# Mixture-of-experts turns of 32 rows in four column strips of TensorE, with a reordered layer loop

**Trace summary.** One profiled execution on the slowest core, in us unless ns is written; L12 is line 12 of the kernel. 1 busy time (PEld: TensorE's weight loads), 2 busy tenths in 40 slices (PEclk: granted clock), 3 DMA queues, 4 the chain that ended last, 5 costly groups with the idle time before them and its releaser, 6 DMA issues.

```text
span 1341.5 us, 19663 instructions
## 1 busy us (share of the span) xinstructions
PE 1240.2 (92%) x7386; PEld 964.5 (72%) x7386; DVE 841.2 (63%) x1244; ACT 690.1 (51%) x992; POOL 46.8 (3%) x14
## 2 busy tenths in 40 slices
PE   5999999999898999899989998967999999999998
PEld 4875678756786788677967796746667676677675
DVE  4318931188487777777777776774665555665555
ACT  4223752147576447644755575523555554565553
POOL 2200012000400000000000000000000000000000
PEclk9999999999998999899999998986999999999999
DMA  7000030000471446145523542425778887788787
GB/s 290 2 0 1 2 127 0 1 1 2 145 272 64 151 163 227 63 156 174 209 86 136 197 183 94 155 107 208 294 301 342 291 327 295 287 332 324 301 317 262
DMA packets 33273, 231.08 MB, mean 172 GB/s; under 512 B 4176, under 2 KB 4688, under 8 KB 5456
## 3 DMA queue, kind: packets, MB, share of 16 engines
q1 hardware_dynamic: 33232, 230.51, 45.8%
HBM read 229.97 MB, written 0.52 MB: 172 GB/s over the span
## 4 chain that ended last, share of the span: by engine, by line
PE 73%; DVE 12%; ACT 7%; issue 5%; DMA 2%; SPq 0%; DVEq 0%; ACTq 0%
PE bank L76 17%; PE bank L78 16%; PE bank L77 16%; PE bank L1637 10%; PE bank L572 5%; DVE w_lo L94 3%; PE bank L597 3%; ACT w_hi L85 3%; ACT p_lay L834 2%; PE bank L620 2%; PE bank L1599 2%; DVE s_own L503 2%; PE bank L1155 1%; DMA raw<-w_stream 1%; DVE raw L503 1%
## 5 line engine op out<-in xcount | busy, mean ns | idle before, releaser
L94 DVE TENSOR_TENSOR w_lo<-raw,w_hi 128x2048 fp32r<-128x2048 f32 x74 | 170.6, 2306 | 50.6 <-ACT w_hi L85 50.4
L85 ACT ACTIVATE w_hi<-raw 128x2048 fp32r<-128x2048 f32 x78 | 149.4, 1920 | 71.1 <-PE bank L78 70.9
L1350 DVE TENSOR_TENSOR w_lo<-raw,w_hi 128x2048 fp32r<-128x2048 f32 x60 | 137.4, 2291 | 70.7 <-ACT w_hi L1343 70.7
L1343 ACT ACTIVATE w_hi<-raw 128x2048 fp32r<-128x2048 f32 x60 | 115.1, 1918 | 111.6 <-DMA raw<-w_stream 110.7
L1637 PE MATMUL bank<-raw_down,hidden_T 128*128 128x512 f32 x320 | 142.2, 592 | 0.0
L76 PE MATMUL bank<-w_hi,xg_hi 128*128 128x512 f32 x324 | 135.4, 418 | 1.6 <-issue 0.8
L78 PE MATMUL bank<-w_hi,xg_lo 128*128 128x512 f32 x324 | 128.3, 396 | 0.0
L77 PE MATMUL bank<-w_lo,xg_hi 128*128 128x512 f32 x324 | 128.1, 395 | 0.0
L76 PE MATMUL bank<-hT_hi,w_hi 128*128 128x256 f32 x384 | 110.6, 288 | 2.4 <-DVE hT_lo L918 2.4
L78 PE MATMUL bank<-hT_hi,w_lo 128*128 128x256 f32 x384 | 109.7, 286 | 0.0
L77 PE MATMUL bank<-hT_lo,w_hi 128*128 128x256 f32 x384 | 109.6, 286 | 0.0
(11 more groups left out here) (242 smaller groups left out, 2629.3 us busy)
## 6 DMA issues: line engine op xcount, KB each, us to landing
raw<-w_stream SPq DMA_DIRECT2D x135, 1024.0 KB, 5.2
raw_down<-w_stream SPq DMA_DIRECT2D x44, 1024.0 KB, 4.8
raw_up<-w_stream SPq DMA_DIRECT2D x21, 1024.0 KB, 8.8
raw<-ctx_t SPq DMA_DIRECT2D x8, 1024.0 KB, 6.7
rows<-layer_rows SPq DMA_DIRECT2D x4, 1280.0 KB, 6.6
raw<-w_cross SPq DMA_DIRECT2D x4, 1024.0 KB, 6.3
v_all<-mask SPq DMA_DIRECT2D x1, 1024.0 KB, 6.9
x_res<-x SPq DMA_DIRECT2D x1, 512.0 KB, 3.5
```

Source lines behind the costliest of these rows:

```text
L85: act.activation(dst[:].rearrange("p k n -> p (k n)"), m.raw[:, s % RING, :], ACT.Copy).then_inc(m.hi_done[s % RING], 1)
L94: eng.tensor_tensor(l_[:].rearrange("p k n -> p (k n)"), m.raw[:, s % RING, :], h[:].rearrange("p k n -> p (k n)").bitcast(F32), ALU.subtr ...
L1343: act.activation(m.up_hi[s][:].rearrange("p k n -> p (k n)"), m.up_raw[s], ACT.Copy).then_inc(m.up_hi_done[s], 1)
L1350: dve.tensor_tensor(m.up_lo[s][:].rearrange("p k n -> p (k n)"), m.up_raw[s], m.up_hi[s][:].rearrange("p k n -> p (k n)").bitcast(F32), AL ...
```

**Old kernel.**

- median of three runs: 1343.55 us (1338.7 to 1345.37)
- the profiled execution: own time, span: 1343.32 us, 1341.5 us
- PE busy: 1240.2 us, 92% of the span
- DVE, ACT busy: 841.2 us (63%), 690.1 us (51%)
- DMA: 231.08 MB, mean 172 GB/s
- chain that ended last: PE 73%, DVE 12%, ACT 7%, issue 5%, DMA 2%
- DVE builds the first `pick` of the expert stage: at 919.1 us
- 950 to 1300 us: PE busy 49.8 to 50 us in each 50 us, granted clock 1.00, 289 to 322 GB/s

**Computes.**

```python
E, TOPK, D, F = 8, 2, 512, 2048          # 256 tokens, 512 assignments
weights, selected = jax.lax.top_k(inputs @ gate_kernel, TOPK)
weights = softmax(weights)
# every assignment (token, expert e):
layer_3 = (silu(x @ w0[e]) * (x @ w1[e])) @ wo[e]     # w0, w1: 512x2048, wo: 2048x512
out = sum over the two assignments of weights * layer_3
x = x + out
```

**Patch.** Expert stage: a turn has at most 32 rows of one expert, and as many turns go to an expert as its rows need (at least one). The 32 gathered rows (`xg`, in plain f32) are the stationary operand in each of four column strips of TensorE, and strip s multiplies them with piece s of the matrix, so that the four 512-column pieces of `w0` (then `w1`) run side by side and end in the four quarters of the partitions of one PSUM bank. The down projection does the same with the four row blocks of `wo`; the scatter's `pick_T`, with the slots repeated in the four quarters, also adds up the four parts. No piece is split, all twelve pieces of an expert have a buffer of their own, and an expert's pieces are loaded once, each as soon as the last turn of the expert before has used that buffer. The scatter and the add of a turn are done in the next turn.

Layers: ACT and DVE split the weight units 9 and 10, and the units of FF2, at other points of their order; PE's order of scores, values, transposes and feed-forward blocks is moved about; in the layer norm one subtract-and-multiply is issued while ACT takes the root.

```diff
-EXTRA = (B * P * 2 - 1) // (P + 1)
+STRIPS = 4
+SLOTS = P // STRIPS
+EXTRA = (B * P * 2 - 1) // SLOTS
...
 def sp_moe(sp, m):
...
-        for k in range(UP_RING, N_UP + 2):
-            up(k)
-        down(0)
...
+    with sp.Fori(0, E - 1) as e:
+        last = sp.value_load(m.last_turn[0:1, bass.ds(e + 1, 1)], min_val=0, max_val=E + EXTRA - 1)
+        for k in range(EU):
+            if k < STRIPS * UP_GROUPS:
+                sp.wait_ge(m.up_mm, last * UP_GROUPS + (k // STRIPS + 1))
+            else:
+                sp.wait_ge(m.down_mm, last + 1)
+            sp.dma_start(m.piece[k].rearrange("p k n -> p (k n)"), m.dram["w_stream"][
+                bass.ds(e * EU + (L * LU + EU + k), 1)].rearrange("a p n -> (a p) n")).then_inc(m.piece_loaded[k], 16)
...
 def pe_moe(pe, m):
...
+        def up(group):
+            for s in range(STRIPS):
+                loaded(STRIPS * group + s)
             for k in range(KT):
...
+                for s in range(STRIPS):
+                    last = pe.matmul(m.bank[group][strip(s), :], m.xg[:, k, :], m.piece[STRIPS * group + s][:, k, :],
+                                     start=k == 0, stop=k == KT - 1, tile_position=(0, s * SLOTS))
+            last.then_inc(m.up_mm, 1)
+
+        pe.wait_ge(m.xg_done, i + 1)
+        up(0)
+        scatter(i)
         for b in range(B):
...
+        up(1)
+        pe.wait_ge(m.acc_done, i * B + B)
         gather(i + 1)
...
+        for k in range(KT):
+            for s in range(STRIPS):
+                last = pe.matmul(m.bank[Y_BANK][strip(s), :],
+                                 m.hidden_T[:, k * P + s * SLOTS:k * P + (s + 1) * SLOTS],
+                                 m.piece[STRIPS * UP_GROUPS + s][:, k, :], start=k == 0, stop=k == KT - 1,
+                                 tile_position=(0, s * SLOTS))
+        last.then_inc(m.down_mm, 1)
+    scatter(n)
...
-def ln_scale(dve, m, step, src, t, n):
+def ln_scale(dve, m, step, src, t, n, meanwhile=None):
...
+    if meanwhile is not None:
+        step.done(meanwhile())
     dve.wait_ge(m.ln_rooted, (n - 1) * B + t + 1)
...
+        hidden_by_feature(4)
+        hidden_by_feature(5)
         hidden_turned(0)
         hidden_turned(1)
-        for f in range(FF1_TOK, FF1_OUTS):
-            hidden_by_feature(f)
-        pe.wait_ge(m.relu_done, i * FF1_OUTS + FF1_TOK)
+        hidden_by_feature(6)
+        hidden_by_feature(7)
```

More of the change, by code:

```diff
@@ L40 @@
 EU = 12
-E_ORDER = [("w0", 0), ("w1", 0), ("w0", 1), ("w1", 1), ("w0", 2), ("w1", 2), ("wo", 0), ("w0", 3),
-           ("w1", 3), ("wo", 1), ("wo", 2), ("wo", 3)]
+E_ORDER = [(name, q) for name in ("w0", "w1", "wo") for q in range(4)]
 assert LU % RING == 0 and EU % RING == 0 and S_LAYER % RING == 0 and S_MOE % RING == 0
@@ L54, in wait_unit @@
     eng.wait_ge(sem[s % RING], (iteration * (per // RING) + nth(s)) * each)
+SLOT_BUFFERS = [(k, part) for k in (1, 2, 0) for part in (0, 1)]
 class Memory:
@@ L151, in build_program @@
         common_memory(m)
-        with ExitStack() as m.ctx:
[L153 to L160, removed]
+        with ExitStack() as slots:
+            m.ctx = slots
+            slot_memory(m, SLOT_BUFFERS[:4])
+            with ExitStack() as m.ctx:
+                cross_memory(m)
+            m.ctx = slots
+            slot_memory(m, SLOT_BUFFERS[4:])
+            with ExitStack() as m.ctx:
+                layer_memory(m)
+        with ExitStack() as m.ctx:
+            moe_memory(m)
         block = ctx.enter_context(nc.Block())
@@ L188, in _, with slot_memory @@
             pe_moe(pe, m)
+def slot_memory(m, buffers):
+    for k, part in buffers:
+        (m.w_hi, m.w_lo)[part][k] = m.sb(f"{('w_hi', 'w_lo')[part]}{k}", [P, KT, CHUNK], F32R)
 def common_memory(m):
+    m.w_hi, m.w_lo = [None] * RING, [None] * RING
     m.raw = m.sb("raw", [P, RING, KT * CHUNK])
-    m.w_hi = [None] + [m.sb(f"w_hi{i}", [P, KT, CHUNK], F32R) for i in range(1, RING)]
-    m.w_lo = [None] + [m.sb(f"w_lo{i}", [P, KT, CHUNK], F32R) for i in range(1, RING)]
     m.loaded = m.slot_sems("loaded")
@@ L716, with hidden_place @@
 FF1_TOK_ORDER = ((0, 0), (1, 0), (0, 1), (1, 1))
+FF2_UNIT_AT = (1, 3, 6, 7)
+FF1_ORDER = (4, 5, 0, 1, 2, 3, 6, 7)
+def hidden_place(f):
+    return FF1_ORDER.index(f) + 1
 def layer_memory(m):
@@ L852, in act_layers @@
         exps(1)
+        exps(2)
         values(0)
-        for g in range(2, 6):
-            exps(g)
+        exps(3)
+        unit(9)
+        exps(4)
+        exps(5)
+        transposed(1)
+        exps(6)
         values(1)
-        exps(6)
-        transposed(1)
         exps(7)
@@ L883, in act_layers @@
         unit(13)
[L884 to L887, removed]
+        for p, f in enumerate(FF1_ORDER):
+            act.wait_ge(m.ff1_mm, i * FF1_OUTS + p + 1)
+            if p >= 2:
+                act.wait_ge(m.ff_lo_done, i * FF1_OUTS + p - 1)
             for t in range(2):
-                last = act.activation(m.ff_t[:, f % 2, t * B * P:(t + 1) * B * P], pairs(m.bank[FF1_BANKS[f]])[:, t, :],
+                last = act.activation(m.ff_t[:, p % 2, t * B * P:(t + 1) * B * P], pairs(m.bank[FF1_BANKS[f]])[:, t, :],
                                       ACT.Relu, bias=m.ff1_bias_sb[:, bass.ds(i, 1), 2 * f + t])
             last.then_inc(m.relu_done, 1)
-            if f % 2:
-                unit(14 + f // 2)
+            if p in FF2_UNIT_AT:
+                unit(U_FF2 + FF2_UNIT_AT.index(p))
         unit(18)
@@ L976, in dve_layers @@
         values(0)
-        for g in range(0, SG, 2):
-            if g == 4:
-                values(1)
+        for g in range(4):
             maxima(g)
[L981 to L991, removed]
+        normed(0)
+        normed(1)
+        unit(8)
+        normed(2)
+        values(1)
+        normed(3)
+        maxima(4)
+        maxima(5)
+        transposed(0)
+        maxima(6)
+        maxima(7)
+        normed(4)
+        normed(5)
+        transposed(2)
+        normed(6)
         vector_lo(0)
         transposed(4)
+        normed(7)
         vector_lo(1)
@@ L1158, in values @@
             last.then_inc(m.lpv_mm, 1)
[L1160 to L1165, removed]
+        value_rows(0, 0)
+        for g in range(4):
+            scores(g)
+        value_rows(0, 1)
+        value_rows(1, 0)
+        scores(4)
+        scores(5)
+        transposed(0)
+        scores(6)
+        scores(7)
+        transposed(1)
+        value_rows(1, 1)
         for g in range(SG):
-            if g + 1 < SG:
-                transposed(g + 1)
             values(g)
+            if g + 2 < SG:
+                transposed(g + 2)
         def normed_by_feature(b):
@@ L1244, in pe_layers @@
                 last.then_inc(m.ff2_part, 1)
-EXTRA = (B * P * 2 - 1) // (P + 1)
+STRIPS = 4
+SLOTS = P // STRIPS
+EXTRA = (B * P * 2 - 1) // SLOTS
 TURNS = E + EXTRA + 1
[L1256 to L1261, removed]
+UP_GROUPS = 2
+XG_BANK, TURN_BANK, Y_BANK, OUT_BANKS = 6, 4, 5, (6, 7)
 BELOW_ALL = -3e38
+OVER_SLOTS = [RING + 2 * (k % RING) + part for k, part in SLOT_BUFFERS]
 def moe_memory(m):
+    over_slots = {k: m.sb(f"piece{k}", [P, KT, CHUNK]) for k in OVER_SLOTS}
     m.xn_tok = m.sb("xn_tok", [P, B, D])
-    m.xn_hi = m.sb("xn_hi", [P, B, D], F32R)
-    m.xn_lo = m.sb("xn_lo", [P, B, D], F32R)
     m.xn_T = m.sb("xn_T", [P, KT, B * P])
@@ L1299, in moe_memory @@
-    m.n_crowded = m.sb("n_crowded", [P, 1])
+    m.slot_at = m.sb("slot_at", [P, P])
+    m.lower = m.sb("lower", [P, E + 1, E])
+    m.over = m.sb("over", [P, E])
+    m.over_below = m.sb("over_below", [P, E + 1, E])
+    m.started = m.sb("started", [P, E + 1])
+    m.first_turn = m.sb("first_turn", [P, E + 1])
+    m.reached = m.sb("reached", [P, TURNS, E + 1])
+    m.belongs = m.sb("belongs", [P, TURNS, E])
+    m.turn_first = m.sb("turn_first", [P, TURNS, E])
+    m.turn_base = m.sb("turn_base", [P, TURNS])
@@ L1305, in moe_memory @@
[L1305 to L1312, removed]
@@ L1321, in moe_memory @@
+    m.silu = m.sb("silu", [P, CHUNK])
+    m.hidden = m.sb("hidden", [P, CHUNK])
+    m.hidden_T = m.sb("hidden_T", [P, CHUNK])
     m.y_hi = m.sb("y_hi", [P, D], F32R)
     m.y_lo = m.sb("y_lo", [P, D], F32R)
-    (m.xn2_ready, m.xn2_hi, m.xn2_lo, m.xn2_mm, m.xn2_T, m.logit_mm, m.gap_done, m.gap_exp_done,
-     m.routed_done, m.rank_mm, m.n_ready, m.pick_done, m.gather_mm, m.xg_hi_done, m.xg_lo_done,
+    own = [m.sb(f"piece{k}", [P, KT, CHUNK]) for k in range(3 * RING, EU)]
+    m.piece = ([m.raw[:, k, :].rearrange("p (k n) -> p k n", k=KT) for k in range(RING)]
+               + [over_slots[k][:] for k in range(RING, 3 * RING)] + [w[:] for w in own])
@@ L1325, in moe_memory @@
+    m.piece_loaded = m.loaded + m.sems(" ".join(f"piece_loaded{k}" for k in range(RING, EU)))
+    (m.xn2_ready, m.xn2_mm, m.xn2_T, m.logit_mm, m.gap_done, m.gap_exp_done,
+     m.routed_done, m.rank_mm, m.n_ready, m.pick_done, m.gather_mm, m.xg_done,
      m.pickT_mm, m.pickT_done, m.up_mm, m.silu_done, m.hidden_done, m.hiddenT_mm, m.hidden_T_done,
```

(208 more changed lines are left out.)

190 lines of the change are left out of this document (47 added, 143 removed).

**Outcome.** The edit saved 3.7% of the run time.

The changed kernel took 1293.08 us (median of four runs, 1291.18 to 1295.2), the kernel before 1344.44 us beside it: a ratio of 0.9627, 95% interval 0.9596 to 0.9658. That is 51.4 us less, where 15 less had been forecast.

What follows compares the result with a forecast made beforehand. TensorE was taken to set the end of the expert stage. Expert stage plus 3 us, layer splits minus 13, layer norm minus 5 gave -15 us: 1330 us, range 1285 to 1385, chances 0.50 faster, 0.14 same, 0.36 slower.

Steps and rivals of the forecast that it cites:

- The layer term: Four layers: weight splits moved behind what they hold up save 13 us, the layer norm's overlap 5 us.
- the expert stage, put 3 us longer: Expert stage, first turn to end: 423 us against 420 before, so it hardly moves.
- one piece of the chain per layer: Layers: one chain piece of 1.93 + 1.31 us goes per layer, 13 us in four.
- The layer norm's overlap: Layer norm: the subtraction under the root's wait gives perhaps 0.3 us sixteen times, 5 us.
- A turn's length: Expert stage: strip groups 10.3 us, scatter, transposes and gather 3.3, PSUM copy waits 1.4; a turn of 15 us.
- their number: Expert stage: estimated 20 turns, 16 full ones from 512 assignments and about four for part-filled last turns.
- The forecast's way to a slower kernel: Expert stage: 22 turns of 16 us, low clock kept through most first turns, 1388 us; chance of slower 0.36.
- The four-strip groups: Expert stage matmuls: 16 of 512 columns in four strips should take 3.44 us.
- The price of loading into one set of buffers: Expert changes: 29.5 us load spread over first turns; one-turn experts 31 us each, others 44 for two turns.
- 12 for the low clock behind the gaps: Expert stage: after load gaps of some 7 us, down projection and next turn partly cost double, 12 us.

**Why the forecast had the direction and missed the size.**

The main cause of the 51.4 us is the new order inside the layers' attention. Putting back that order alone made the kernel take 1319.8 us instead of 1293.1, and the four layers 29.7 us longer. The expert stage, the larger part of the edit, is worth about 14 us: with the layers as before and only the experts changed the kernel took 1327.2 us against 1341.1. In the traces the four layers went from 524.0 to 488.0 us, and the stretch from the first `pick` to the end from 422.4 to 413.3.

**The layer term was the step that failed: 18 us forecast, 36 measured.** It makes 18 of the 36 us by which the forecast fell short; 12 more are the expert stage, put 3 us longer and 9 shorter by the traces, and 5 are the routing and the stretch ahead of the layers, put at nothing. Within the layers the forecast took one piece of the chain per layer, a weight split of 1.93 + 1.31 us, as what the reordering removes, 13 us in four. The new attention order is worth 29.7. The larger price stood in the trace of the kernel before, among PE's waits in one layer:

```profile
PE bank L1155 <- DVE pT_lay L967: 5.2, 1, 5.2
```

PE had done the last scores and the first two transposes and waited for DVE to copy the transposed probabilities. DVE in turn was held by maxima, normalisations that waited for ACT's exps, and a 2.28 us weight split, as its timeline of the kernel before shows:

```profile
550.16 0.18 DVE L957 RECIPROCAL inv_lay<-sum_lay 128x4 f32<-128x4 f32 x1 [0.49 <-ACT p_lay L834]
...
550.99 2.28 DVE L94 TENSOR_TENSOR w_lo<-raw,w_hi 128x2048 fp32r<-128x2048 f32 x1
...
553.99 0.68 DVE L967 COPY pT_lay<-bank 128x512 f32<-128x512 f32 x1
```

The change does four groups of maxima ahead, transposes two groups ahead of the values, and does the split later. Over four layers the wait was 20.7 us and is 0.2 us or less in a layer now. And the wait had a second price: in the 6.4 us behind it in the second layer the granted clock was 0.52 (1.00 is 2.4 GHz), and groups of matmuls came at 1.05 us instead of 0.59. That was so for four to six groups a layer and cost 8.5 us in four layers. Together that is about 29 us, against 29.7 by which the attention order changed the layers. Moving only the two weight splits in the kernel before took 8.6 us off the whole, 12.3 off the layers: the wait in the second layer fell from 5.17 to 2.95 us and the slow stretch behind it from six groups to three. What each of the other moves in the attention is worth was not tested. The forecast charged the low clock to the waits of the new expert stage but not to the waits that the old layers already had.

**The layer norm's overlap was sized about right for one norm; its share of the total is not shown.** Issuing the subtraction under the root was put at 0.3 us sixteen times, 5 us. In the traces the time from the addition that feeds a layer norm to the norm's last step fell from 3.54 us (439.64 to 443.18) to 3.18 (430.01 to 433.19), 0.36 us. What it brought to the kernel was not separated from the new feed-forward order: together they are 4.9 us of the layers, and a wait of PE for `p_lay` in the feed-forward part, 5.4 us in four layers, went with them.

**A turn's length was right, and so, in part by luck, was their number.** Forecast were 20 turns of 15 us; there are 20, of 15.14 us at full clock. The number was an estimate of how the rows fall on the experts: two experts with a single turn were assumed and four are there, and the first expert has five turns. The forecast's way to a slower kernel, 1388 us with 22 turns of 16 us, was given without its terms and lies just outside the forecast's own range; it did not come about. The four-strip groups were put at 3.44 us and take 3.43 to 3.64. The Trainium skill, in "TensorEngine Tiling (Array Packing)", section "When to Use Tiling", gives 4x column tiling for a stationary operand of 32 columns; the trace agrees, 16 matmuls in the time of four.

**The price of loading into one set of buffers was too high, and one cost was not foreseen.** The forecast charged 114 us for the seven expert changes (102 for first turns of 29 to 31 us, spread over the load, and 12 for the low clock behind the gaps). What the change of expert looks like, in ACT's timeline of the copies behind each down projection (start us, us):

```profile
947.50 0.60 ACT L1426 ACTIVATE y_hi<-bank 128x512 fp32r<-128x512 f32 x1 [5.43 <-PE bank L1615]
964.33 0.60 ACT L1426 ACTIVATE y_hi<-bank 128x512 fp32r<-128x512 f32 x1 [5.54 <-PE bank L1615]
988.59 0.60 ACT L1426 ACTIVATE y_hi<-bank 128x512 fp32r<-128x512 f32 x1 [7.22 <-PE bank L1615]
...
1054.21 0.60 ACT L1426 ACTIVATE y_hi<-bank 128x512 fp32r<-128x512 f32 x1 [3.84 <-PE bank L1615]
1080.42 0.60 ACT L1426 ACTIVATE y_hi<-bank 128x512 fp32r<-128x512 f32 x1 [7.17 <-PE bank L1615]
...
1110.23 0.60 ACT L1426 ACTIVATE y_hi<-bank 128x512 fp32r<-128x512 f32 x1 [7.09 <-PE bank L1615]
```

The first turn of a new expert takes 24.3 us (964.33 to 988.59) or 26.2 (1054.21 to 1080.42), and about 30 where the expert before had a single turn (29.8 from 1080.42 to 1110.23). So the forecast's 29 to 31 fits three of the seven and is too much for four, whose loads run in part under the last turn of the expert before. The seven first turns sum to 190.8 us, 84.8 more than seven turns of 15.14; with the loads of experts 1 to 7 left out the stage was 85.4 us shorter. That these two agree so closely is partly chance, as that kernel has eight slow down projections of its own.

On the other side, seven of the twelve other turns (the very first one of the stage left aside) take 16.7 to 16.8 us instead of 15.14 (947.50 to 964.33 is one), 12 us in all, since the clock falls in them with no load to wait for. Two of the seven stand just ahead of a change of expert and cost nothing in the end: there the last turn of the old expert and the first of the new take 41.1 us together, and 41.4 where the last turn took 15.14. These two costs and the rest of the small terms leave the stage 9 us shorter where it was put 3 longer; routing is 2.4 us shorter as a split of 2.29 us ahead of the first `pick` is gone.

So the design takes a quarter off PE's work on the experts (twenty turns of 15.14 us are 303, ten of 40.6 were 406) and gives back most of that 103 us: about 85 by loading each expert where the last one still stands, and 12 by the clock. The loads of the expert stage went down from 128 to 96 pieces (the whole traffic from 231.1 to 197.5 MB), but before they ran under PE's work.

Left open: the 2.9 us by which the layers start earlier. The same point lay at 374.0 us in the kernel with only the splits moved, whose first stage has no edit, against 372.2 in the kernel before, so differences of 2 us there come without a cause in the code. But in all four kernels with the new expert stage it lies at 369.3 to 370.3 us, so a part may come from the changed places of the buffers; no run separates this.

**What to carry to other kernels.**

Price a reordering by the longest wait of the limiting engine in that stretch, and add the matmuls behind the wait at the low clock: here 5.2 us of idle cost about 7.3 on average. When a change replaces PE work by loads, compute the time from buffer free to data there at each switch; a fifth of the expert stage was that. A change that bundles two stages is best read by timing a landmark between them in both traces before any theory on either.

**What the runs showed of the hardware.**

The granted clock fell without a long wait. In the turn of the changed kernel whose down projection ends at 947.43 us TensorE ran a gather with 32 moving columns, four transposes and one gap of about 0.8 us, and the down projection behind that then took 5.22 us instead of 3.64. The windows of the changed kernel (gather; transposes and gap; down projection, start and end):

```profile
939.06:940.96 1.90, 1.90 (x18) 1.90 (x19) 0.69 (x1) 0.00 (x0) 0.00 (x0) 1.00 0.00 0
940.96:942.21 1.25, 0.47 (x5) 0.27 (x4) 0.00 (x0) 0.88 (x2) 0.00 (x0) 0.93 0.00 0
942.21:944.20 1.99, 1.99 (x12) 0.65 (x16) 0.00 (x0) 0.00 (x0) 0.00 (x0) 0.50 0.00 0
944.20:947.43 3.23, 3.23 (x28) 0.91 (x24) 0.00 (x0) 0.00 (x0) 0.00 (x0) 0.81 0.00 0
```

Other turns with the same instructions kept 1.00 throughout (the turn from 900.43 to 915.57), and with the loads of experts 1 to 7 left out eight of twenty down projections still took about 5.3 us, so the fall needs no load traffic. A light stretch goes before the fall, but the same stretch stands in the turns that kept their clock; what decides between one turn and the next was not tested. The Trainium skill, in "TensorE: Matmul & The Clock Gate", section "A second HAM failure mode: psum-queue depth-cycling", tells of short idle gaps between groups of matmuls that make the clock swing between its two levels; the fall from 1.00 to 0.50 above is between two such levels, and the gap ahead of it was short, 0.78 us; that gaps cause the fall is not shown here.
